# Attention and experts on one core: the fourth projection among the first unit's scores, maxima added by small matmuls, one split buffer per batch

## What was changed

Every batch gets a split buffer of its own (those of batches 2 and 3 lie where the weights of expert groups 0 and 1 will come), so the waits for packing before the buffers are used again go. The loads of the first three expert weights move from before the packing to steps 3 and 4. Before the steps only three batches are projected; the fourth's `qk` follows the second piece of scores of unit 0, its `v` the fourth. For units 0 and 1 the maxima no longer go by a transfer: `scores_t` has 96 rows, and for each head a second matmul of 16 rows, with a mask of ones in that head's two rows (`head_rows`), adds the maximum from `nmt`. The first transposed piece of unit 0 moves from step 2 to step 1. GpSimd's lowest part is made in two halves, adding the projection bias moves into steps 1 to 4, and the warm-up grows by four matmuls.

```diff
-WARM_UP = 11
+BY_MATMUL = 2
+WARM_UP = 13
...
-        spl = place("spl", [P, 2, 3 * 2, 2 * T], BF16)
+        spl = [place(f"spl{b}", [P, 3 * 2, 2 * T], BF16) for b in range(2)]
...
+        spl += [nc.alloc_sbuf_tensor_at(f"spl{b}", [P, 3 * 2, 2 * T], BF16, offset=w13_at[b - 2]) for b in (2, 3)]
...
# sync
-            for g in range(3):
-                load_w13(g)
...
-            late = list(range(3, 8))
+            late = {3: (2, 0), 4: (1,), 5: (3, 4), 6: (5,), 7: (6, 7)}
             for s in range(1, 2 * B + 6):
-                if s <= NU:
+                if BY_MATMUL < s <= NU:
                     u = s - 1
                     sp.wait_ge(misc_free, MISC["negmax", u] + 1)
                     sp.dma_start(pack[u // 2][KP:KP + 2, :, 0, u % 2, :], nmt[:, u % 2, :])\
...
-                if late:
-                    load_w13(late.pop(0))
-                    if not late:
-                        load_w2(0)
+                for g in late.get(s, ()):
+                    load_w13(g)
+                if s == 7:
+                    load_w2(0)
...
# gpsimd
-                if b >= 2:
-                    pool.wait_ge(packed[b - 2], 16 * N_PACK)
-                pool.tensor_tensor(out=spl[:, b % 2, 4:6, :].rearrange("p a n -> p (a n)"),
...
+                for a in range(2):
+                    pool.tensor_tensor(out=spl[b][:, 4 + a, :],
+                                       in0=res[:, b % 2, 2 * a:2 * a + 2, :].rearrange("p m t -> p (m t)"),
+                                       in1=spl[b][:, 2 + a, :], op=ALU.subtract).then_inc(l_ready, 1)
...
+                causal_zero(STP * (s - 1))
+                if s <= B:
+                    add_bias(s - 1)
...
# scalar
                 act.wait_ge(qk_ps, b + 1)
-                if b >= 2:
-                    act.wait_ge(packed[b - 2], 16 * N_PACK)
...
# tensor
             transpose_x(0)
-            for b in range(B):
+            keep_clock(2, 7)
+            for b in range(B - 1):
                 qk(b)
-                if b + 1 < B:
-                    transpose_x(b + 1)
+                transpose_x(b + 1)
                 v(b)
...
-                if j == 0:
-                    pe.wait_ge(negrow_in[u % 2], 16 * (u // 2 + 1))
+                by_matmul = u < BY_MATMUL
+                if j == 0 and by_matmul:
+                    pe.wait_ge(misc_free, MISC["negmax", u] + 1)
+                elif j == 0:
+                    pe.wait_ge(negrow_in[u % 2], 16 * ((u - BY_MATMUL) // 2 + 1))
...
+                for i, h in enumerate(heads):
+                    mm = pe.matmul(o[:, i * w:(i + 1) * w], k_of(b, g, h, lo, lo + P, rows), q_of(b, g, h, lo, T, rows),
+                                   start=not by_matmul or i * w % 512 == 0, stop=not by_matmul,
+                                   skip_group_check=by_matmul)
+                if by_matmul:
+                    for i, h in enumerate(heads):
+                        mm = pe.matmul(o[:, i * w:(i + 1) * w], head_rows[:, h:h + 1].to_broadcast([2 * HG, P]),
+                                       nmt[:, u % 2, lo:T], start=False, stop=True, skip_group_check=True)
...
-                if s == 2:
-                    scores_t(0, 0)
+                if s == 0:
+                    qk(3)
...
                 scores(s, 3)
+                if s == 0:
+                    v(3)
...
-                if s > 1 and proj is None:
+                if s and proj is None:
                     scores_t(s - 1, 0)
...
# vector
-            for b in range(B):
+            for b in range(B - 1):
+                residues(b)
+                values(b)
...
                 for p in range(2, PIECES):
                     row_max(s, p)
+                    if p == 3 and s == 0:
+                        residues(B - 1)
+                        values(B - 1)
```

More of the change, by code:

```diff
@@ L61 @@
 N_PACK = 1 + len(PARTS) + sum(pq > pk for pq, pk in PARTS)
-ATTN_CONSTS = 2
+ATTN_CONSTS = 3
 MOE_CONSTS = 5 + NT // 2 + NG // 2
@@ L100, in build @@
         causal = sb("causal", [P, P], BF16)
+        head_rows = sb("head_rows", [2 * HG, HG], BF16)
         before = sb("before", [P, 7, P], BF16)
@@ L352, in _ @@
                              ones[0:2 * HG, :]).then_inc(packed[b], 16)
-            for g in range(3):
-                load_w13(g)
             for b in range(B):
-                pair = spl[:, b % 2, :, :]
+                pair = spl[b]
                 for n, (pq, pk) in enumerate(PARTS):
@@ L363, in _ @@
                     if n == 4:
-                        sp.wait_ge(l_ready, b + 1)
+                        sp.wait_ge(l_ready, 2 * (b + 1))
                     dst = pack[b][n:KP:len(PARTS), :, :, :, :]
@@ L385, in _ @@
                         sp.wait_ge(packed[b], 16 * N_PACK)
-                    sp.wait_ge(l_ready, B)
+                    sp.wait_ge(l_ready, 2 * B)
                     sp.wait_ge(v_ready, HT * B)
-                if late:
-                    load_w13(late.pop(0))
-                    if not late:
-                        load_w2(0)
+                for g in late.get(s, ()):
+                    load_w13(g)
+                if s == 7:
+                    load_w2(0)
                 for b in range(B):
@@ L454, in _ @@
                 pool.wait_ge(m_ready, b + 1)
-                if b >= 2:
-                    pool.wait_ge(packed[b - 2], 16 * N_PACK)
-                pool.tensor_tensor(out=spl[:, b % 2, 4:6, :].rearrange("p a n -> p (a n)"),
-                                   in0=res[:, b % 2, :, :].rearrange("p m t -> p (m t)"),
-                                   in1=spl[:, b % 2, 2:4, :].rearrange("p a n -> p (a n)"),
-                                   op=ALU.subtract).then_inc(l_ready, 1)
+                for a in range(2):
+                    pool.tensor_tensor(out=spl[b][:, 4 + a, :],
+                                       in0=res[:, b % 2, 2 * a:2 * a + 2, :].rearrange("p m t -> p (m t)"),
+                                       in1=spl[b][:, 2 + a, :], op=ALU.subtract).then_inc(l_ready, 1)
                 if b == 0:
@@ L464, in _, with add_bias @@
                         pool.memset(vz[:, n::B, :, D:], 1.0).then_inc(v_ones, 1)
+                if b == 1:
+                    link(pool.memset(head_rows[:, :], 0.0))
+                    link(pool.affine_select(out=head_rows[:, :], in_=head_rows[:, :], compare_op=ALU.not_equal,
+                                            fill=1.0, base=0, pattern=[[-1, HG]], channel_multiplier=1))
+                    pool.affine_select(out=head_rows[:, :], in_=head_rows[:, :], compare_op=ALU.not_equal, fill=1.0,
+                                       base=-HG, pattern=[[-1, HG]], channel_multiplier=1).then_inc(attn_const, 1)
+                    link(pool.memset(id16[:, :], 0.0))
+                    pool.affine_select(out=id16[:, :], in_=id16[:, :], compare_op=ALU.not_equal, fill=1.0, base=0,
+                                       pattern=[[-1, P]], channel_multiplier=1).then_inc(attn_const, 1)
+                    link(pool.memset(causal[:, :], 0.0))
+                    pool.affine_select(out=causal[:, :], in_=causal[:, :], compare_op=ALU.is_ge, fill=MASKED, base=0,
+                                       pattern=[[-1, P]], channel_multiplier=1).then_inc(attn_const, 1)
+            def add_bias(b):
                 pool.wait_ge(xn_ready, HT * (b + 1))
@@ L471, in _ @@
                                        op=ALU.add).then_inc(xb_ready, 1)
[L472 to L479, removed]
             def causal_zero(n):
@@ L531, in _ @@
             for s in range(1, NU):
-                if s == 2:
-                    causal_zero(0)
                 if s >= 2:
@@ L536, in _ @@
                     causal_zero(STP * (s - 2) + 2)
-                if s > 1:
-                    causal_zero(STP * (s - 1))
+                causal_zero(STP * (s - 1))
+                if s <= B:
+                    add_bias(s - 1)
                 if BATCH["project"](s) is not None:
@@ L588, in _ @@
                 act.wait_ge(qk_ps, b + 1)
-                if b >= 2:
-                    act.wait_ge(packed[b - 2], 16 * N_PACK)
                 for m in range(4):
-                    act.activation(spl[:, b % 2, m // 2, (m % 2) * T:(m % 2 + 1) * T],
+                    act.activation(spl[b][:, m // 2, (m % 2) * T:(m % 2 + 1) * T],
                                    ps[1 + b % 2][:, m * T:(m + 1) * T], ACT.Identity,
@@ L597, in _ @@
                 act.wait_ge(r_ready, 4 * (b + 1))
-                act.activation(spl[:, b % 2, 2:4, :].rearrange("p a n -> p (a n)"),
+                act.activation(spl[b][:, 2:4, :].rearrange("p a n -> p (a n)"),
                                res[:, b % 2, :, :].rearrange("p m t -> p (m t)"), ACT.Copy).then_inc(m_ready, 1)
@@ L609, in copy_negmax @@
                 act.wait_ge(misc_ps, MISC["negmax", u] + 1)
-                if u >= 2:
-                    act.wait_ge(negrow_in[u % 2], 16 * (u // 2))
+                if u >= BY_MATMUL + 2:
```

(20 more changed lines are left out.)

## The program it belongs to

```python
qkv = layernorm(x) @ w_attn + b_attn
q, k, v = split(qkv)                        # per batch: 16 heads, 256 tokens, 16 dims
att = where(causal, (q @ k.T) / sqrt(16), -inf)
y = softmax(att) @ v
x = x + y @ w_proj + b_proj
probs = softmax(layernorm(x) @ router_w.T)  # top 8 of 64, weights renormalised
x = x + sum_over_chosen(w * (silu(xg @ w1.T) * (xg @ v1.T)) @ w2)
```

## Where the time went without the edit

| | before |
|---|---|
| time, median of 3 runs | 205.6 us (202.85 to 206.06) |
| the profiled execution | 201.5 us, its span 199.6 us |
| TensorE matmul busy | 166.0 us (83%) |
| VectorE busy | 122.7 us (61%) |
| ScalarE busy | 79.1 us (40%) |
| GpSimd busy | 70.0 us (35%) |
| moved by DMA | 34.05 MB |
| in the chain that ended last: packing transfers, all DMA | 7%, 12% |

### One profiled run, no edit

How to read it: one execution, slowest core, us unless ns; L and a number is a source line. 1 busy time by engine, 2 the same in 40 slices (tenths; PEclk the granted TensorE clock), 3 DMA queues, 4 the chain that set the end, 5 groups by cost and what they waited for, 6 DMA issues and landing times.

```text
span 199.6 us, 4071 instructions
## 1 busy us (share of the span) xinstructions
PE 166.0 (83%) x1526; PEld 112.6 (56%) x1529; DVE 122.7 (61%) x324; ACT 79.1 (40%) x156; POOL 70.0 (35%) x108
## 2 busy tenths in 40 slices
PE   6799918788699999897898996859399899999960
PEld 2488806534476777566676652335166567776540
DVE  3588603597587899999448729971045355616462
ACT  2145223502664665647685137551014322423110
POOL 1318565260428378238470101867321300000000
PEclk9999996999999999999999999985859999999998
DMA  6999998995723895461467992435836562000005
GB/s 185 299 334 277 213 221 191 223 206 103 295 48 126 292 309 197 131 268 67 160 240 224 360 250 84 112 97 172 222 110 166 142 198 79 0 3 3 0 3 210
DMA packets 16957, 34.05 MB, mean 171 GB/s; under 512 B 2792, under 2 KB 11176, under 8 KB 16936
## 3 DMA queue, kind: packets, MB, share of 16 engines
q1 hardware_dynamic: 16168, 31.14, 53.3%
q0 software_dynamic: 768, 2.62, 4.7%
HBM read 23.92 MB, written 2.36 MB: 132 GB/s over the span
## 4 chain that ended last, share of the span: by engine, by line
PE 49%; DVE 14%; DMA 12%; ACT 7%; issue 5%; SPq 4%; POOL 3%; another core or an unknown queue 3%; DVEq 0%; POOLq 0%; ACTq 0%
PE pair L1040 11%; DMA pack<-spl 7%; PE pair L1106 5%; PE pair L1031 5%; PE pair L757 5%; PE pair L862 3%; PE pair L888 3%; DVE nm L1190 3%; PE pair L836 2%; DMA pack<-nmt 2%; PE pair L803 2%; SPq L368 2%; POOL grow L557 2%; DVE res L1169 2%
## 5 line engine op out<-in xcount | busy, mean ns | idle before, releaser
L1190 DVE TENSOR_REDUCE nm<-pair 128x2 f32<-128x512 f32 (+1 forms) x48 | 31.5, 685 | 6.3 <-PE pair L803 6.0
L1040 PE MATMUL pair<-y,onehot 128*128 128x256 bf16 x204 | 29.0, 289 | 3.7 <-issue 2.3
L485 POOL TENSOR_SCALAR_AFFINE_SELECT pt<-pt 128x512 f32<-128x512 f32 (+1 forms) x24 | 18.8, 787 | 27.9 <-ACT pt L606 27.7
L606 ACT ACTIVATE pt<-pair 128x1024 f32<-128x1024 f32 x24 | 24.0, 1022 | 9.4 <-PE pair L836 9.2
L1040 PEld LDWEIGHTS pair<-y,onehot 128*128 128x128 bf16 x204 | 19.8, 103 | 11.3 <-issue 7.8
L557 POOL DMA_INDIRECT grow<-xrow,tok_i x16 | 15.7, 982 | 17.1 <-DVE gate L1356 11.6
L1363 DVE SCALAR_TENSOR_TENSOR yr<-pair,gate,y 128x256 f32<-128x256 f32 x16 | 7.0, 480 | 23.7 <-ACT y L731 17.7
L757 PE MATMUL pair<-xnt,w_qk 128*128 128x256 f32 x64 | 16.5, 415 | 5.6 <-ACT xnt L582 5.6
L803 PE MATMUL pair<-pack 96*128 96x256 bf16 (+1 forms) x128 | 18.3, 245 | 0.0
L800 PE MATMUL pair<-causal,id 128*128 128x256 bf16 (+1 forms) x48 | 15.0, 313 | 3.7 <-DVE nm L1190 3.3
L757 PEld LDWEIGHTS pair<-xnt,w_qk 128*128 128x128 f32 x64 | 13.0, 208 | 8.9 <-ACT xnt L582 7.0
(11 more groups left out here) (144 smaller groups left out, 286.8 us busy)
## 6 DMA issues: line engine op xcount, KB each, us to landing
w<-in_w SPq DMA_DIRECT2D x16, 768.0 KB, 6.2
w<-in_w SPq DMA_DIRECT2D x16, 384.0 KB, 6.7
pack<-spl SPq DMA_DIRECT2D x16, 256.0 KB
pack<-spl SPq DMA_DIRECT2D x16, 128.0 KB
x_sb<-in_x SPq DMA_DIRECT2D x4, 256.0 KB, 4.7
x_tok<-x_sb SPq DMA_DIRECT2D x32, 32.0 KB
xrow<-rows SPq DMA_DIRECT2D x3, 320.0 KB, 2.7
out<-x_tok SPq DMA_DIRECT2D x3, 256.0 KB, 2.5
```

The source lines that it names most:

```text
L485: pool.affine_select(out=v, in_=v, compare_op=ALU.is_ge, fill=0.0, base=0, pattern=[[0, 4 if j < 2 else 8], [1, P]], channel_multiplier=-1)\
L606: act.activation(pt[:, n % (2 * STP), :], ps[1 + n % 2][:, :], ACT.Exp).then_inc(exp_done, 1)
L1040: mm = pe.matmul(bank(t // 2)[:, (t % 2) * C:(t % 2 + 1) * C], onehot[:, g % 4, t * P:(t + 1) * P], y3[:, g % 4, n, :], start=False, stop= ...
L1190: dve.tensor_reduce(nm[:, u % 2, qt, h0:h0 + nh], bank(p % 2).rearrange("q (h k) -> q h k", k=w), AX.X, ALU.max, negate=True).then_inc(max ...
```

## Forecast, written ahead of the run

The prediction took the kernel's head to be bound by transfers, not arithmetic. Its terms, 7.5 + 1.6 - 1.9, about 7.2 us saved, gave 198.4 us, with a range of 194.5 to 202.5 us.

## On the chip

New time over old: 1.0168, so slower.

The changed kernel takes 206.7 us (median of 10 runs, 205.19 to 207.99), the kernel before 202.95 us in 10 runs beside it. The ratio is 1.0168 with a 95% interval of 1.0123 to 1.0212: slower by 1.7%, and whether it is 2% is open, since 2% lies inside the interval. The forecast was 198.4 us. The span of the profiled execution is 206.0 us (before: 199.6 us). The times given here are medians of all runs, while a ratio is formed only from runs within 1.5% of the fastest one of the same kernel.

The account below looks back on a forecast made before the run.

Parts of the forecast that it names:

- the units which follow keep the shift: Units after unit 0, held by TensorE and VectorE, were expected to stay earlier by what the head gained, about 7.2 us.
- The gain of 7.5 us for unit 0: Attention head: maxima of unit 0 transposed at about 36.2 us instead of 43.73, since first scores no longer wait for packing.
- The price of the small matmuls: Matmuls for the maxima: three groups per unit, at most 0.61 us each, 3.7 us in all, half in idle time.
- the 1.60 us that one of them had held TensorE: Units 0 and 1: matmuls replace two transfers of maxima, one of which held TensorE; counted as 1.6 us saved.
- The one way to a slower time that was named: Three delayed weight loads hold up maxima transfers and first expert groups, some 8 us more than the gain; about 210 us.
- its 7.2 us: Whole kernel: the predicted saving, 7.5 us for unit 0 plus 1.6 for the transfer minus 1.9 for the small matmuls.

## Afterwards

### Why the prediction was wrong

**The main cause: TensorE ran at 1.2 GHz for 20 us.** In the changed kernel TensorE waits 1.49 us and 0.99 us between 35 and 39 us for VectorE, which has the fourth batch's residues among the maxima of unit 0. Right behind this the granted clock falls from 2.4 to 1.2 GHz, at about 40 us, and it stays there until 60 us while TensorE is busy for 19.85 of 20 us. With only these gaps filled by 12 useless matmuls the clock stayed at 2.4 GHz in this stretch and the kernel took 199.86 us and not 206.7 us. With only the small matmuls padded from 16 to 128 rows the clock still fell but was back at 43 us, and the kernel took 199.83 us. By these times either remedy is worth 6.8 to 6.9 us; by the ratios to the kernel before, 1.0168 with the change, 0.9828 with the gaps filled and 0.9878 with the padding, it is 6.9 and 5.9 us (3.4% and 2.9% of 202.95 us). A loss of 1.7% turns into a gain of 1.2 to 1.7%. In this kernel the long low stretch needed both: the gaps, without which the clock did not fall, and the 16-row matmuls, without which it came back within 4 us.

The Trainium skill, page "TensorE: Matmul & The Clock Gate", section "What's actually happening", says that the default state of the clock is throttled and that activity releases it. The first fall agrees with that in kind: it comes after waits. The return does not follow from TensorE being busy in the profile's sense, since it was busy for 20 us before the clock rose. Why it stayed down with matmuls of 16 rows is not shown by any run here. A kernel that sends these maxima by transfers again had no 16-row matmuls and was low until just before 56 us, for almost 10 us after a wait of 4.2 us, so their shape is not the only thing that counts. Nor is the length the same each time: with nothing altered ahead of 60 us, only the last bias added later, a profiled run was low for some 17 us, and one of that kernel's four runs took 198.0 us, at a mean clock of 0.950 where the others had 0.925 to 0.933.

**The step that failed first: that the units which follow keep the shift.** The forecast took the work of steps 1 and 2 at the pace of the rows before, at 2.4 GHz. Its sum had no term for the clock, though the kernel before shows the same thing in small: a wait of 4.88 us that ends at 30.76 us, and a little over 3 us at 1.2 GHz (about 30.6 to 34 us). The forecast removed that gap and did not ask whether the new order makes another. The runs showed 20 us at 1.2 GHz in its place: between the transpose of unit 0's maxima and the first product with the values the changed kernel takes 17.0 us where the kernel before takes 10.8 us.

**The gain of 7.5 us for unit 0 was too large.** The forecast had the maxima of the first unit transposed at 36.2 us, 7.5 us earlier than before. The transpose came at 39.14 us, 4.6 us earlier than before. The first scores started at 27.83 us and not at 25.9 us, since TensorE waited 1.55 us for the causal mask, which GpSimd makes behind the split and the new selection mask. The two operations that split the maxima took 0.46 and 1.08 us beside GpSimd's split of the last batch, where before they took 0.21 and 0.18 us: 1.2 us more. These make up the missing 3 us.

**The price of the small matmuls was about right at 2.4 GHz.** The forecast put it at no more than 0.61 us for a group of four, 3.7 us for all six groups, half of that in the path. With the clock kept up a group takes 0.54 us in the chain. The lead over the kernel before shrinks by 1.3 us between the first and the second product (50.1 against 54.5 us, then 58.28 against 61.38 us), where one unit's groups and some of the other's lie. At 1.2 GHz a group took 0.96 us.

**With the gaps filled the transfers were right to go, but for another reason.** The forecast counted the 1.60 us that one of them had held TensorE. In the new order they would cost more: with the maxima sent by transfers again TensorE waited for the first one 4.2 us, behind the packing. With the gaps filled as well the kernel took 203.73 us, against 199.86 us with the small matmuls. With the gaps left open it was the other way round, 204.63 us with transfers against 206.7 us with the small matmuls, and the clock was low in both profiles.

**A second loss was not seen.** The forecast had no term for it. Adding the projection bias moved into steps 1 to 4 on GpSimd. The last add goes before the reciprocal roots of batch 0, and the layernorm that waits for them then runs on VectorE beside a GpSimd memset: 2.52 us where it takes 0.89 us alone, and TensorE waits 1.47 us for it. With that add one step later and the gaps filled the kernel took 196.16 us, 3.7 us less than with the gaps filled only; 1.6 us of that is this loss, and 1.7 us a like delay that the kernel before has too, the removal of which is luck. With the bias later alone, and the gaps left open, it took 202.36 us.

**The one way to a slower time that was named was the wrong one.** It was that the later weight loads would hold up the transfers of the maxima and the first experts. They didn't: from the last projection of the attention (109.33 and 115.66 us) to the end (199.6 and 206.0 us) the two kernels take 90.3 us each, and in the changed kernel no transfer of maxima stands among TensorE's waits of 0.2 us or more.

**The forecast started from a level that was too high.** It took its 7.2 us off 205.6 us, the median of three runs; ten runs gave 202.95 us, from which the same saving would lead to 195.75 us.

So reordering was sound once two side effects were taken out: with the clock kept up and the bias moved the kernel took 196.16 us, 3.8% less than the kernel before and a little below the 198.4 us forecast. Part of this is luck, the 1.7 us above.

### What to carry to other kernels

When work is reordered, look for the waits that the new order gives to TensorE, also short ones in a row, and look at the granted clock in the stretch behind them before anything else is explained; a dozen useless matmuls in the gap are a test and may be the cure. A matmul of few rows inside a stretch at the low clock can be padded with zero rows, which adds no columns; here it took the kernel from 206.7 to 199.83 us, so try it before shaping work to save rows. Take several runs: how long the clock stays low varied between executions. When small work moves to another place in GpSimd's program, check which VectorE operations it pushes beside a long memset or mask.

### What the runs showed of the hardware

- After waits of 1.49 and 0.99 us with 1.2 us of work between them, and a third of 0.33 us, the clock went from 2.4 to 1.2 GHz at about 39.7 us; no single wait in this stretch was longer.
- At 1.2 GHz, 20 us of matmuls with only 0.15 us idle passed before it came back, where 20 of the 120 matmuls had 16 rows. With those on 128 rows, zeros in 112 of them, it was back in under 4 us. With the clock at 2.4 GHz at the start the same 16-row matmuls did not bring it down (granted clock 1.00 from 40 to 55 us with the gaps filled).
- A group of four 16-row matmuls of 256 columns took 0.54 us at 2.4 GHz, on 128 rows 0.44 us, and the 128-row causal matmul of 256 columns behind it 0.22 and 0.11 us.
- A VectorE operation on 128x2 elements took 2.06 us when it started beside a GpSimd mask of 2.41 us, and 0.40 us otherwise.
